# Order of the reciprocals, the row statistics and GpSimd's power in the third attention layer

**Profiler page.** One profiled execution on the slowest core, in us unless ns is written; L12 is line 12 of the kernel. 1 busy time (PEld: TensorE's weight loads), 2 busy tenths in 40 slices (PEclk: granted clock), 3 DMA queues, 4 the chain that ended last, 5 costly groups with the idle time before them and its releaser, 6 DMA issues.

```text
span 751.6 us, 14577 instructions
## 1 busy us (share of the span) xinstructions
PE 663.0 (88%) x5052; PEld 553.6 (74%) x5052; DVE 600.2 (80%) x1657; ACT 479.7 (64%) x1203; POOL 418.8 (56%) x535
## 2 busy tenths in 40 slices
PE   4998969885899989969998988989888999999974
PEld 3897867663589845758787877777667999999952
DVE  5676369898856788888778998997788799999666
ACT  3553557957845378737776666666434699999810
POOL 2544675984600226414554477478774277777764
PEclk9999986989999999989999999999999899999998
DMA  8987003300010050049000011015346399999393
GB/s 326 307 264 264 1 16 100 114 1 1 4 43 1 1 211 2 1 148 359 16 1 1 2 56 56 25 49 176 110 140 217 115 315 322 311 322 316 120 371 151
DMA packets 47522, 100.63 MB, mean 134 GB/s; under 512 B 7349, under 2 KB 27782, under 8 KB 45940
## 3 DMA queue, kind: packets, MB, share of 16 engines
q1 hardware_dynamic: 40196, 82.46, 32.4%
q0 software_dynamic: 7248, 17.18, 6.2%
HBM read 60.17 MB, written 43.12 MB: 137 GB/s over the span
## 4 chain that ended last, share of the span: by engine, by line
PE 41%; DVE 33%; ACT 12%; POOL 6%; issue 5%; DMA 3%; SPq 0%; DVEq 0%; POOLq 0%; ACTq 0%
PE bank L320 9%; PE bank L321 9%; PE bank L322 9%; DVE sc L2048 3%; DVE qf L2062 3%; PE bank L2649 3%; DVE qf L2057 2%; ACT p L2000 2%; DVE X L2464 2%; ACT p L985 2%; DVE st L346 1%; POOL hl L793 1%; DVE op6l L2037 1%; DVE qs L2056 1%; PE bank L1950 1%
## 5 line engine op out<-in xcount | busy, mean ns | idle before, releaser
L2860 POOL DMA_INDIRECT rows_out<-ye,di x87 | 95.8, 1101 | 42.6 <-ACT ye L2737 21.5
L2097 POOL TENSOR_SCALAR p<-p,ri 128x256 f32<-128x256 f32 x128 | 74.0, 589 | 75.9 <-DVE ri L2042 75.2
L2000 ACT ACTIVATE p<-sc,mn 128x256 f32<-128x256 f32 x128 | 64.1, 502 | 37.3 <-DVE mn L2048 37.2
L2327 POOL DMA_INDIRECT slots_in<-row,si x64 | 67.2, 1050 | 16.6 <-issue 15.3
L320 PE MATMUL bank<-x7h,w7h 128*96 128x192 f32 x232 | 63.8, 275 | 0.0
L321 PE MATMUL bank<-x7l,w7h 128*96 128x192 f32 x232 | 59.4, 256 | 0.0
L322 PE MATMUL bank<-x7h,w7l 128*96 128x192 f32 x232 | 59.3, 255 | 0.0
L360 POOL TENSOR_TENSOR rs<-ve,neghalf 128x2 f32<-128x2 f32 x32 | 23.1, 725 | 61.5 <-DVE ve L354 61.1
L320 PE MATMUL bank<-w7h,h7h 96*128 96x256 f32 x164 | 49.2, 300 | 5.9 <-DVE h7l L2440 5.0
L1937 PE MATMUL bank<-ident,p 128*128 128x128 f32 x256 | 41.1, 284 | 14.1 <-POOL p L2097 13.4
L2154 DVE TENSOR_TENSOR w7l<-w7f,w7h 128x640 fp32r<-128x640 f32 x60 | 48.9, 815 | 2.3 <-ACT w7h L2149 1.9
(11 more groups left out here) (448 smaller groups left out, 2583.0 us busy)
## 6 DMA issues: line engine op xcount, KB each, us to landing
w7f<-in_w SPq DMA_DIRECT2D x64, 320.0 KB, 4.5
xe<-slots_in SPq DMA_DIRECT2D x29, 432.0 KB, 5.5
slots_in<-zt SPq DMA_DIRECT2D x7, 1728.0 KB, 19.9
rows_out<-zt SPq DMA_DIRECT2D x8, 1024.0 KB, 10.7
rw<-rows_out SPq DMA_DIRECT2D x4, 2048.0 KB, 9.1
w0raw<-in_w SPq DMA_DIRECT2D x3, 768.0 KB, 11.5
wo<-in_w_o SPq DMA_DIRECT2D x1, 2048.0 KB, 11.8
raw<-in_w SPq DMA_DIRECT2D x2, 704.0 KB, 7.3
```

The costliest lines, as they stand in the source:

```text
L2000: a = A.activation(m.p6[k2 % 5][:, s, :], m.sc6[k2 % 3][:, s, :], ACT.Exp, bias=m.mn6[k2 % 5][:, s:s + 1], scale=-1.0, accum_out=m.su6[k2 ...
L2097: i = G.tensor_scalar(m.p6[j][:, s, :], m.p6[j][:, s, :], m.ri6[j][:, s:s + 1], 1.0, ALU.mult, ALU.mult)
L2327: G.indirect_dma_start(out=m.buf_in, out_offset=bass.IndirectOffsetOnAxis(ap=m.si7[:, t, j:j + 1], axis=0), in_=m.row7[:, t, :], in_offset ...
L2860: G.indirect_dma_start(out=m.buf_out, out_offset=bass.IndirectOffsetOnAxis(ap=m.di7[:, q:q + 1], axis=0), in_=m.ye7[q % NY][:], in_offset= ...
```

**Timings so far.**

| | value |
|---|---|
| time, median of three | 753.75 us |
| profiled execution: its time / its span | 753.26 us / 751.6 us |
| granted TensorE clock, mean | 0.951 |
| busy, TensorE / VectorE / ScalarE / GpSimd | 663.0 / 600.2 / 479.7 / 418.8 us |
| busy from 340 to 395 us (55 us), TensorE / VectorE / ScalarE / GpSimd | 52.93 / 43.52 / 40.62 / 30.12 us |
| busy from 410 to 440 us (30 us), TensorE / VectorE / ScalarE / GpSimd | 28.28 / 28.04 / 18.50 / 13.47 us |
| granted clock, 397 to 404 / 404 to 412 / 453 to 456 / 456 to 461 us | 1.00 / 0.79 / 0.99 / 0.67 |

**Reference program.**

```python
x = x + _L3_xattn_ref(_layernorm(x), ctx, seg_id, ...)
x = x + _L3_ffn_ref(_layernorm(x), ...)

def _L3_xattn_ref(q, kv, seg_id, ...):
    ...
    scores = (einsum('bhqd,bkhd->bhqk', q_nope, k_nope) + einsum('bhqr,bkr->bhqk', q_rope, k_rope)) * scale
    scores = where(good[:, None], scores, NEG)
    attn = softmax(scores, axis=-1)
    out = einsum('bhqk,bkhd->bqhd', attn, v).reshape(b, lq, H * HD)
    return out @ W_o

def _layernorm(x, axis=-1, eps=1e-05):
    m = mean(x, axis); v = var(x, axis)
    return (x - m) / sqrt(v + eps)

def _L3_ffn_ref(hidden_states, gate_w, ...):
    router_logits = x @ gate_w          # 64 experts
    routing_weights, selected = top_k(router_logits, 8)
    ...
```

**Patch.** In VectorE's order the reciprocals of a step come first, then the low half of the heads' output, then the router's mask and slots. The statistics of the first tile of a group are taken at the end of the step that adds the output to x, those of the second tile and the variance one step later, where both were. GpSimd takes the power of the variances one step later, after the multiplication of that step's probabilities and not after the one before. The last group, `g` 3, whose statistics come after the 74 steps, stays as it was.

```diff
+            if 4 <= k < 68:
+                j = (k - 4) % 5
+                V.wait_ge(*ex.at(k - 3))
+                V.reciprocal(m.ri6[j][:], m.su6[j][:]).then_inc(ri.sem, 1)
+            if 9 <= k and k % 2 == 0:
+                q = (k - 10) // 2
+                V.wait_ge(*oh.at(q + 1))
+                V.tensor_tensor(m.op6l[q % 2][:], B[6][:, 0:256], m.op6h[q % 2][:].bitcast(F32),
+                                ALU.subtract).then_inc(ol.sem, 1)
             if k >= 26:
                 g, ago = routing(k)
                 if ago == 7:
                     r.vector_mask(g, bank)
                 if ago == 9:
                     r.vector_slots(g, bank)
-            if 9 <= k and k % 2 == 0:
-                q = (k - 10) // 2
-                V.wait_ge(*oh.at(q + 1))
-                V.tensor_tensor(m.op6l[q % 2][:], B[6][:, 0:256], m.op6h[q % 2][:].bitcast(F32),
-                                ALU.subtract).then_inc(ol.sem, 1)
-            if 4 <= k < 68:
-                j = (k - 4) % 5
-                V.wait_ge(*ex.at(k - 3))
-                V.reciprocal(m.ri6[j][:], m.su6[j][:]).then_inc(ri.sem, 1)
...
                 if ago == 1:
-                    r.vector_stats(g, done)
+                    r.norm.vector_stats(2 * g + 1, done(2 * g + 1))
+                    r.norm.vector_var(g)
                 if ago == 2:
                     r.norm.vector_apply(g)
...
                     t = 2 * g + q
                     V.tensor_tensor(m.X[:, t, :], B[7][:, q * 256:q * 256 + 256], m.X[:, t, :],
                                     ALU.add).then_inc(x.sem, 1)
+                if g < 3:
+                    r.norm.vector_stats(2 * g, done(2 * g))
...
     def gpsimd():
...
-                if ago == 1:
+                if ago == 2:
                     r.norm.gpsimd_rstd(g)
```

**Predicted.** The layer was taken as bound by VectorE together with its loop with the other engines. Three groups at 1.2 us (3.6 us) plus 1 us for reciprocals gave 4.6 us gained: 749.2 us, range 746 to 753 us.

**Effect.** Slower: a run takes 0.59% more time than it did.

The changed kernel took 757.82 us (median of 42 runs), the kernel before 753.72 us (42 runs). The ratio is 1.0059, with a 95% interval of 1.0038 to 1.0079, so it is slower, by 4.1 us of the medians. Single times scatter more than that for either kernel (749.89 to 760.80 us before, 755.11 to 765.63 us after). So the traces are compared step by step here, and not span against span (751.6 and 759.0 us).

The account below looks back on a forecast made before the run.

Parts of the forecast that it names:

- The reciprocals: Set ahead of VectorE's wait for the high half, at most 0.15 us from each of 14 loops, an estimated 1 us.
- The stall of TensorE: At the groups' statistics, TensorE's wait for the probabilities shrinks from 2.0 to about 0.8 us.
- Part of the low clock: Granted clock of 0.79 and 0.67 behind TensorE's stalls; part of it counted within the 1.2 us net per group.
- VectorE's wait for the later power: At the normalised rows, VectorE should stand about 1 us for a power set behind 1.40 us of probabilities.
- The net of statistics and power: At the three groups' statistics, a net gain of 1.2 us each, part of the low clock included: 3.6 us.
- half of the statistics: 0.43 us and the aggregate move into the step before, where VectorE had idle time.
- The strongest way to the other side: VectorE's wait for the power costs its full 1 us and more per group, clock drops anyway: about 755 us.

**Why the prediction was wrong.**

A gain of 4.6 us, to 749.2 us, had been forecast; the kernel came out at 757.8 us, 0.59% slower. The main cause of the net loss is the new order of VectorE's instructions in the steps with router work. Applied alone to the kernel before, that order made steps 26 to 66 of the layer 4.04 us longer (128.55 to 132.59 us, from VectorE's first masking in step 26 to that in step 66, one profiled execution each) and the kernel 3.5 us slower (756.52 beside 753.01 us). The granted clock fell to 0.50, the lower level of 1.2 GHz, at two places of these steps in either execution, so the clock doesn't explain the 4.04 us. With the router's work set first again and all the rest of the change kept, 3.84 us of the stretch came back, with one such low place in it in place of two, and the kernel took 753.37 us.

- **The reciprocals, forecast at 1 us.** The prediction reasoned that a reciprocal ahead of VectorE's wait for the high half of the heads runs in idle time. That held in the pairs without router work: steps 3 to 26 took 62.16 us instead of 62.72, a gain of 0.56 us. The step that failed is that these pairs were taken for the whole. The reciprocal was moved ahead of the router's mask and slots as well, and it has a wait of its own, for the exponentials. In step 34 of group 0 VectorE before did 1.7 us of slots while ScalarE finished, and then found everything ready; after, it stood 0.69 us and did the slots behind that. The router's work had been the filler of the wait. The whole change made steps 31 to 34, 47 to 50 and 63 to 66 together 4.39 us longer. With the reciprocal alone ahead of the router's work the stretch grew by 3.64 us, with the reciprocal behind the router's work and ahead of the low half by 0.05 us. The prediction didn't price this part of the diff at all.
- **The stall of TensorE, forecast to shrink from 2.0 to 0.8 us.** Right where it was looked for, 0.90 us after, and wrong as a gain. TensorE ran ahead and stood three steps later for ScalarE's copy of the turned rows, 1.78, 1.86 and 1.86 us in the three groups; before, no wait of TensorE for that copy shows. Its waits of 0.3 us and more in the steps with the statistics grew from 6.8 to 8.3 us.
- **Part of the low clock, forecast as gained.** Not borne out. It went in group 0 (0.79 from 404 to 412 us before, 1.00 after). In group 1 it only moved, from 0.67 at 456 to 461 us to 0.57 at 465 to 469 us, and group 2, with 1.00 before, now had 0.66 from 519 to 524 us, both right behind the new stall of 1.86 us. In steps 26 to 66 the clock fell to 0.50 at two places before, and at two after.
- **VectorE's wait for the later power, forecast at about 1 us.** Right: 0.98 us in group 0, 3.0 us in the three groups.
- **The net of statistics and power, forecast at 1.2 us gained for each group.** Wrong in sign: this part alone lost 1.79 us in the stretch (130.34 for 128.55 us) and the kernel took 754.97 beside 753.01 us. The step that failed is that TensorE's shorter stall was counted as time won. With the early statistics alone and the power in its old place, TensorE still stalled for 1.32 us at the probabilities, yet the stretch was 126.00 us, the shortest of all. In these executions, one of each kernel, the early statistics are worth 2.55 us and the later power costs 4.34 us, the clock included: it was low at two places before, at none with the early statistics alone, and at one with the power moved too. That half of the statistics would go into idle time was right: VectorE's wait for the high half in step 26 was 0.91 us before and 0.36 us with the early statistics alone. Of these 4.34 us, the steps with the statistics show 0.75, 0.70 and 0.65 us in the three groups. 1.58 us more came in one place, where TensorE had run ahead, stood 1.85 us for ScalarE's copy of the turned rows, and its clock went down to 0.83 and 0.75.
- **The strongest way to the other side** had been named as the wait for the power, with 755 us. It exists, down to the clock that drops all the same, and with the clock in it the later power costs as much as the new order. With its partner, the early statistics, which pay for more than half of it, it came to 755.0 us in place of 753.0. So of the net loss it made 1.79 us of the stretch and the order 4.04 us.

The parts add up: 4.04 for the order, 4.34 for the power and -2.55 for the statistics are 5.83 us, and the whole change measured 5.61 us. They agree in the sum more than place by place, as the low clock stood in other steps in each execution: steps 42 to 47 took 17.08 us with the whole change, with the low clock in them, and 16.10 us with the order alone, without it.

That a wait of 0.69 us at an instruction of 0.17 us delays 1.7 us of ready work behind it is what the traces of VectorE show. By the Trainium skill, "PSUM — Partial Sum Buffer", section "Engine vs sequencer instructions", the queues of ScalarE, VectorE and GpSimdE are strict FIFO. The trace agrees with that rule: in step 34 no instruction of the slots began ahead of the waiting reciprocal.

How much of the later power's 4.34 us is the wait and how much the clock stays open, and the whole change with the power alone put back wasn't tried. The low clock behind the stall on the copied rows stood in steps 31 to 34 with the statistics part alone (11.50 us for that stretch), around step 47 with the router's work first again (clock 0.71 from 460 to 465 us, 11.60 us for steps 47 to 50), and in steps 46 and 62 with the whole change. Why it came behind some of these stalls and not behind others of the same length stays open too.

**What to carry to other kernels.**

When an instruction is moved forward in an engine's order, its wait moves with it. Look at what stood ahead of it, and whether that work was ready and filled the wait: here 1.7 us of router work covered a wait of 0.69 us, and the instruction of 0.17 us that went ahead of it uncovered it. Read a change of order step by step in every kind of step that it touches, not in the plainest one. And shortening another engine's stall isn't a gain as long as the engine that sets the pace pays for it: moving work off the pace-setter into its idle time (2.55 us here, in one execution that had no low clock) paid, trading TensorE's stall for its wait didn't. Look also whether such a stall is gone or has moved: here 0.90 us remained of 2.02 us at the probabilities, and 1.78 us came up three steps later.

**What the runs showed of the hardware.**

Stretches of the same instructions repeat closely between kernels and executions: the router's stretch of steps 31 to 34 took 9.91 us before and with the router's work first again, 9.92 us in the two others that kept its wait-free order and had no low clock in these steps, and 11.20 and 11.21 us in the two with the full new order. A difference of 0.1 us could be read there, when whole executions of one kernel lay up to 11 us apart.

That spread goes with TensorE's granted clock. The changed kernel had one run of 755.14 us at a mean clock of 0.953 and one of 764.49 us at 0.940. In the profiled pair 2.86 us arose ahead of the changed layer, with 0.86 and 0.81 from 100 to 200 us. By the Trainium skill, "TensorE: Matmul & The Clock Gate", section "What's actually happening", the clock's default is throttled and activity releases it, and how many matmuls run slow differs from run to run. The stalls agree with it: behind 2.02 us of standing the clock was 0.79 for 8 us. But a stall doesn't always bring it. With the early statistics alone TensorE stood 1.32 us in its matmuls at the same place, and the clock stayed at 1.00. In the kernel before it stood 2.31 us in group 2, longer than the 1.81 us of its matmul row in group 0, and the clock behind it was 1.00:

```profile
508.51 0.66 PE L1937 MATMUL bank<-ident,p 128*128 128x128 f32 x4 [2.31 <-POOL p L2097]
508.00:516.00 8.00, 7.34 (x59) 6.31 (x61) 6.28 (x23) 5.52 (x17) 7.06 (x11) 1.00 0.23 78
```
